# Constant matmul products in the waits between two stages, and small operations of the cross step moved from VectorE to ScalarE and GpSimd

## The chip, the cores and the metric

The kernel runs on one core of a Trainium2 chip. The core has five engines: TensorE (PE, matrix products into PSUM), VectorE (DVE), ScalarE (ACT), GpSimd (POOL, which reads and writes SBUF only) and SyncE (SP, which here issues DMAs). Each works through its own instructions in order; semaphores tie them together. The metric is the device time of one execution in microseconds (us), as the median of several.

## The reference

A post-norm decoder layer on x (32 x 256 x 256) with a context of 32 x 77 x 256, in float32:

```python
x = layernorm(x + attention(x, Wq, Wkv, Wo))            # 16 heads of 64
x = layernorm(x + cross(x, ctx, w_cq, w_c, w_q, W_l))   # c = x[b], q = ctx[b]
x = layernorm(x + tree_ffn(x))                          # depth 8, 256 leaves
```

The cross stage, which the change touches, computes for each of the 32 batches

```python
s = (c @ w_c + b_c)[:, None] + (q @ w_q + b_q)[None, :] + (c * w_cq) @ q.T + b_cq
a = softmax(s, axis=1);  c2q = a @ q
b = softmax(max(s, axis=1));  q2c = b @ c
z = concat([c, c2q, c * c2q, c * q2c]) @ W_l.T + b_l
```

and the tree stage 255 sigmoid gates, the 256 leaf probabilities as products along the tree, and their product with the leaf values and an output matrix.

## The kernel before

There are two blocks, each with one hand-ordered instruction list per engine and a barrier in between. The first, `attention`, goes through the tokens in 64 tiles of 128 and stores y_rows to HBM. Its last product on PE is `project_out(NT - 1)` (L435); DVE's norm of that tile, and SP's last stores, follow.

The second, `cross_and_tree`, is a software pipeline over the 32 batches: `for t in STEPS`, t from -2 to 34. In step t, PE does (L991 to L1013) `project(t, 0)` into z_ps, `turn_a_and_spread_max(t+1)` (L913), `turn_leaves(t-2)`, `turn_y2(t-1)`, `attend(t+1)` (L938), `project(t, 1)`, `turn_c(t+2)` (L947), `gate(t-1)`, `scores(t+2)` (L968) and `tree_out(t-2)`. So batch b's scores are made in step b-2, its attention in step b-1, its z and the second norm in step b, its gates in step b+1, its leaves' product in step b+2 and the third norm (DVE, POOL) in step b+3. Matrix operands are split into a high and a low part (c_hi and c_lo, u, w, we), the high one rounded by ACT and the low one subtracted by DVE or POOL, and three products stand for one; the rest of the products are plain float32. In the trace a plain float32 product shows as two MATMUL rows.

What the change and the prediction speak of:

- `scores` (L968): s_ps gets q @ w_q by two products of wq_rows (w_q spread over 128 columns, made once in `cross_constants`, L704) with qT (L974), then c times g_mat (L978). g_mat is qT scaled by ACT (`tilt`, L1017).
- DVE `row_max` (L1133): neg_smax, then smax (L1139), which PE transposes in `turn_a_and_spread_max`. ACT makes a_sb from s_ps and neg_smax (L1085), and scales it (L1093).
- q2 (L1173): q2_raw times 1/ebsum, on DVE. ACT scales w4 with it (w4q, L1054), POOL adds w1_id (we, L1238), ACT rounds it (we_hi, L1066), POOL subtracts (we_lo, L1247).
- The second norm: DVE statistics (L1183, L1187), veps[0] = variance + EPS (L1190, DVE), the power -1/2 on POOL (rstd[0], L1242), the shift -mean*rstd on DVE (L1217), y2 on ACT (L1078). The first product of `project(t+1, 0)` waits for y2 of t. The third norm: veps[1] (L1206, DVE), rstd[1] (L1254) and y3 (L1259) on POOL.
- POOL's order in a step (L1231 on): c_lo (L1235), we, rstd[0], w_lo (L1245), we_lo, rstd[1], y3.
- `project(t, 0)` (L896) needs u_hi and u_lo first, w_lo after seven products, c_lo and we_lo after thirteen.
- SP's `load_qT(b)` (L852) waits for scores(b-2) and g_mat(b-2).

Of the kernel before, what the change touches and what calls it, by code (L numbers as in the profile page):

```python
# [35 lines left out]
W23_AT, LEAF_AT = BT, 2 * BT  # L36
TAIL = NT - BT
# [42 lines left out]
def decoder_layer(nc, xT, x_rows, ctx_in, ctxT, Wq, Wkv, Wo, w_cq, b_cq, w_c, b_c, w_q, b_q, WlT, b_l, fWq, routersT,  # L80
                  leafT, WoutT, Wout_b, out):
    with ExitStack() as top:
# [16 lines left out]
        cst["wq_rows"] = sb("wq_rows", [P, KT, P])  # L99
# [11 lines left out]
def attention(nc, sem, xT, x_rows, Wq, Wkv, Wo, small, big, cst, y_rows, y_stored):  # L111
    with ExitStack() as ctx:
# [78 lines left out]
        with nc.allow_non_contiguous_dma("small vectors"), nc.Block() as block:  # L191
# [72 lines left out]
            def _(pe):  # L264
# [170 lines left out]
                project_out(NT - 1)  # L435

# [237 lines left out]
            def _(pool):  # L674
# [24 lines left out]
                def cross_constants():  # L699
                    pool.wait_ge(small_in, NSMALL)  # L700
                    for k in range(KT):
                        part = cst["w1_id"][:, k, k * P:(k + 1) * P]
                        chain(pool.tensor_tensor(part, part, ident[:], ALU.add))
                    for k in range(KT):  # L704
                        chain(pool.tensor_scalar(cst["wq_rows"][:, k, :], cst["ones"][:], cst["vec3"][:, 2, k:k + 1], None,
                                                 ALU.mult))
# [42 lines left out]
def cross_and_tree(nc, sem, ctx_in, ctxT, cst, y_rows, y_stored, out):  # L749
    with ExitStack() as ctx:  # L750
# [15 lines left out]
        g_mat = sb("g_mat", [P, KT, NQ])  # L766
        c_nat = [sb(f"c_nat{u}", [P, CT, D]) for u in range(2)]
# [57 lines left out]
        z_done = [sem(f"z_done{ct}") for ct in range(CT)]  # L825
        z_stats_done, z_mean_done, z_var_done = sem("z_stats_done"), sem("z_mean_done"), sem("z_var_done")
# [18 lines left out]
        with nc.Block() as block:  # L845
            @block.sync
            def _(sp):
# [4 lines left out]
                def load_qT(b):  # L852
                    after(sp, scores_done, b - 2)
# [32 lines left out]
            def _(pe):  # L886
# [81 lines left out]
                def scores(t):  # L968
# [4 lines left out]
                    for k in range(KT):  # L973
                        pe.matmul(s_ps, cst["wq_rows"][:, k, :], qT[t % 2][:, k, :].unsqueeze(1).broadcast_to([P, CT, NQ]),  # L974
                                  start=(k == 0), stop=False)
# [14 lines left out]

                for t in STEPS:  # L991
                    if live(t):
                        project(t, 0)
                    if live(t + 1):
                        turn_a_and_spread_max(t + 1)
# [4 lines left out]
                    if live(t - 1) and t < L:  # L1000
                        turn_y2(t - 1)
                    if live(t + 1):
# [5 lines left out]
                    if live(t - 1):  # L1008
                        gate(t - 1)
                    if live(t + 2):  # L1010
# [5 lines left out]
            def _(act):  # L1016
# [14 lines left out]
                for t in STEPS:  # L1031
# [15 lines left out]
                    if live(t + 1):  # L1047
                        after(act, c2q_done, t + 1)
                        after(act, z_done[1], t - 1)
                        act.activation(u_r[(t + 1) % 2][0][:], c2q_ps[:], ACT.Copy).then_inc(u_hi_done, 1)  # L1050
                        after(act, q2_done, t + 1)
# [12 lines left out]
                    if live(t + 1):  # L1064
                        after(act, we_done, t + 1)
                        act.activation(we_r[(t + 1) % 2][0][:], we32[:], ACT.Copy).then_inc(we_hi_done, 1)  # L1066
                    if live(t - 1):
# [5 lines left out]
                    if live(t):  # L1073
# [6 lines left out]
                        ins.then_inc(y2_done, 1)  # L1080
                    if live(t + 2):
                        after(act, neg_smax_done, t + 2)
                        after(act, turned_done, t + 1)
                        for ct in range(CT):
# [14 lines left out]
            def _(dve):  # L1099
# [33 lines left out]
                def row_max(t):  # L1133
# [3 lines left out]
                    after(dve, neg_smax_done, t)  # L1137
                    after(dve, turned_done, t - 1)
                    dve.tensor_scalar(smax[:], neg_smax[:], -1.0, const[:], ALU.mult, ALU.add).then_inc(smax_done, 1)  # L1139
# [5 lines left out]
                for t in STEPS:  # L1145
# [17 lines left out]
                    if live(t + 1):  # L1163
                        after(dve, b_exp_done, t + 1)
                        for k in range(KT):
# [4 lines left out]
                        after(dve, eb_inv_done, t + 1)  # L1170
                        after(dve, q2_sum_done, t + 1)
                        after(dve, w4_scaled, t)
                        dve.tensor_scalar(q2[:], q2_raw[:], ebinv[:], None, ALU.mult).then_inc(q2_done, 1)  # L1173
# [7 lines left out]
                    if live(t):  # L1181
# [7 lines left out]
                        dve.wait_ge(z_mean_done, t + 1)  # L1189
                        dve.tensor_scalar(veps[0][:], mv[0][:, :, 1], EPS, None, ALU.add).then_inc(z_var_done, 1)  # L1190
                    if live(t + 1):
                        dve.tensor_tensor(u_r[v_][1][:], c2q_ps[:], f(u_r[v_][0][:]), ALU.subtract).then_inc(u_lo_done, 1)
                    if live(t - 3):
# [10 lines left out]
                        after(dve, r3_mean_done, b)  # L1204
                        after(dve, r3_rstd_done, b - 1)
                        dve.tensor_scalar(veps[1][:], mv[n][:, :, 1], EPS, None, ALU.add).then_inc(r3_var_done, 1)  # L1206
# [23 lines left out]
            def _(pool):  # L1230
                for t in STEPS:  # L1231
# [11 lines left out]
                    if live(t + 1):  # L1243
                        after(pool, w_hi_done, t + 1)
                        pool.tensor_tensor(w_r[v_][1][:], w32[:], f(w_r[v_][0][:]), ALU.subtract).then_inc(w_lo_done, 1)  # L1245
                        after(pool, we_hi_done, t + 1)
                        pool.tensor_tensor(we_r[v_][1][:], we32[:], f(we_r[v_][0][:]), ALU.subtract).then_inc(we_lo_done, 1)  # L1247
                    if live(t - 3):
# [59 lines left out]
```

## Time and profile before

| | |
|---|---|
| median of 3 runs | 1311.78 us (1311.44 to 1312.06) |
| the profiled execution | 1312.08 us |
| its span, first to last instruction | 1310.3 us |
| mean granted clock of TensorE | 0.986 |

The profile comes from one execution. A row of its timeline has the start in us from the span's start, the duration, the engine and the line, the operation with output and inputs, their sizes, and in brackets the idle time of the engine just ahead of it and what ended it. PEld is PE's weight load. A merged row (x2 and more) runs from the first to the last of its instructions. Consecutive operations of one engine may overlap by some hundredths of a microsecond, so distances are taken from start to start.

### The profile page before, as it was taken

The numbers are of one execution on the slowest core, as the hardware profiler recorded it, in microseconds if no ns is written. First come the engines' busy times: TensorE is split into PE (matmuls) and PEld (weight loads), VectorE is DVE, ScalarE is ACT, GpSimd is POOL, SyncE is SP. The second block draws the span as 40 slices with busy tenths as digits, with TensorE's granted clock in tenths as the row PEclk, the third lists the DMA queues.
The fourth block names the chain that finished last, engine by engine and source line by source line (L and its number), as shares of the span: only waits on it lengthen the run. The fifth ranks groups of instructions, "written<-read, shape, count | busy, mean of one in ns | idle before, by whom it ended". The sixth has DMA issues, their size and how long they took to land. (4 is left out here: it accounts for less than half of the span.)

```text
span 1310.3 us, 44455 instructions
## 1 busy us (share of the span) xinstructions
PE 1269.2 (97%) x19170; PEld 1119.3 (85%) x19170; DVE 940.3 (72%) x2163; ACT 578.0 (44%) x1181; POOL 432.1 (33%) x418
## 2 busy tenths in 40 slices
PE   9999999999999999999999999995899999999996
PEld 7878888888888888888888888884799999999995
DVE  5666666666666666666666666684499999999996
ACT  5323332333223233332332323221688888888782
POOL 0121220211112112111111111110457887777775
PEclk9999999999999999999999999998799999999998
DMA  6001111011010110101111110011112112222211
GB/s 201 11 18 40 46 35 43 18 38 39 19 43 18 36 42 19 39 22 34 32 30 36 26 34 22 23 51 52 39 38 63 57 54 62 64 64 64 65 41 41
DMA packets 57545, 56.16 MB, mean 43 GB/s; under 512 B 9315, under 2 KB 51718, under 8 KB 57350
## 3 DMA queue, kind: packets, MB, share of 16 engines
q1 hardware_dynamic: 57062, 52.80, 13.8%
q8 instruction: 152, 2.49, 0.8%
q10 hardware_dynamic: 288, 0.52, 0.1%
q14 instruction: 43, 0.35, 0.1%
HBM read 36.51 MB, written 16.78 MB: 41 GB/s over the span
## 5 line engine op out<-in xcount | busy, mean ns | idle before, releaser
L696 POOL TENSOR_TENSOR prob<-prob,rowinv 128x512 f32<-128x512 f32 x64 | 67.4, 1054 | 511.2 <-DVE rowinv L568 511.2
L575 DVE STREAM_TRANSPOSE probT<-prob 32x512 f32<-32x512 f32 x256 | 180.0, 703 | 40.3 <-POOL prob L696 37.7
L288 PE MATMUL proj_ps<-xT_hi,w_hi 128*128 128x512 f32 x512 | 207.8, 406 | 0.9 <-DVE qT L540 0.6
L288 PE MATMUL proj_ps<-xT_hi,w_lo 128*128 128x512 f32 x512 | 200.4, 391 | 0.1
L288 PE MATMUL proj_ps<-xT_lo,w_hi 128*128 128x512 f32 x512 | 199.7, 390 | 0.0
L373 PE MATMUL o_ps<-wo_hi,vecT_hi 128*128 128x256 f32 x512 | 143.4, 280 | 2.8 <-DVE vecT_lo L634 2.8
L373 PE MATMUL o_ps<-wo_hi,vecT_lo 128*128 128x256 f32 x512 | 143.1, 280 | 0.0
L373 PE MATMUL o_ps<-wo_lo,vecT_hi 128*128 128x256 f32 x512 | 142.9, 279 | 0.0
L471 ACT ACTIVATE prob<-prob 128x512 f32<-128x512 f32 x64 | 40.4, 632 | 224.8 <-DVE prob L559 224.8
L554 DVE TENSOR_REDUCE rowmax<-score_ps 128x16 f32<-128x512 f32 x64 | 44.3, 692 | 111.8 <-PE score_ps L342 111.7
L501 ACT ACTIVATE vecT_hi<-vecT_ps 128x1024 fp32r<-128x1024 f32 x64 | 65.7, 1027 | 119.2 <-PE vecT_ps L357 118.9
L288 PEld LDWEIGHTS proj_ps<-xT_hi,w_lo 128*128 128x128 f32 x512 | 96.1, 188 | 22.4 <-DVE w_lo L616 0.4
L691 POOL TENSOR_TENSOR rstd<-veps,neg_half 128x1 f32<-128x1 f32 x64 | 35.3, 551 | 239.1 <-DVE veps L590 239.1
L288 PEld LDWEIGHTS proj_ps<-xT_hi,w_hi 128*128 128x128 f32 x512 | 96.0, 188 | 20.8 <-DVE qT L540 1.0
L288 PEld LDWEIGHTS proj_ps<-xT_lo,w_hi 128*128 128x128 f32 x512 | 96.3, 188 | 17.0 <-DVE xT_lo L609 0.4
L450 ACT ACTIVATE qT<-proj_ps 128x512 f32<-128x512 f32 x95 | 56.4, 593 | 122.6 <-PE proj_ps L288 122.6
L325 PE MATMUL proj_ps<-w_hi,xT_hi 128*128 128x512 f32 x256 | 106.9, 417 | 0.9 <-DVE v L540 0.7
L450 ACT ACTIVATE kT<-proj_ps 128x512 f32<-128x512 f32 x96 | 56.9, 593 | 109.3 <-PE proj_ps L288 109.3
L634 DVE TENSOR_TENSOR vecT_lo<-vecT_ps,vecT_hi 128x1024 fp32r<-128x1024 f32 x64 | 78.4, 1225 | 31.9 <-ACT vecT_hi L501 31.9
L373 PEld LDWEIGHTS o_ps<-wo_hi,vecT_hi 128*128 128x128 f32 x512 | 95.8, 187 | 6.0 <-DVE vecT_lo L634 3.6
L325 PE MATMUL proj_ps<-w_hi,xT_lo 128*128 128x512 f32 x256 | 100.3, 392 | 0.0
L325 PE MATMUL proj_ps<-w_lo,xT_hi 128*128 128x512 f32 x256 | 100.2, 391 | 0.0
(171 smaller groups left out, 3342.0 us busy)
## 6 DMA issues: line engine op xcount, KB each, us to landing
x_res<-in_x_rows_dram SPq DMA_DIRECT2D x64, 128.0 KB, 2.1
y_rows<-y_nat SPq DMA_DIRECT2D x256, 32.0 KB, 1.6
c_nat<-y_rows SPq DMA_DIRECT2D x32, 256.0 KB, 2.8
out_dram<-y SPq DMA_DIRECT2D x64, 128.0 KB, 1.8
x_cols<-in_xT_dram SPq DMA_DIRECT2D x15, 512.0 KB, 4.2
cqT<-in_ctxT_dram SPq DMA_DIRECT2D x32, 77.0 KB, 2.4
q_nat<-in_ctx_dram SPq DMA_DIRECT2D x32, 77.0 KB
qT<-in_L_attn_Wkv_dram SPq DMA_DIRECT2D x2, 512.0 KB, 7.5
```

Source lines behind the costliest of these rows:

```text
L288: ins = pe.matmul(dst[:], w[:, j, k, cols], t[:, k, :], start=(m == 0), stop=(m == 5))
L325: ins = pe.matmul(dst[:], t[:, k, toks], w[:, 2, k, cols], start=(m == 0), stop=(m == 5))
L373: ins = pe.matmul(o_ps, t[:, c, :], w[:, c, :], start=(m == 0), stop=(m == 3 * HC - 1))
L450: act.activation(dst, proj_ps[bank_of(n)][:], ACT.Copy).then_inc(evac[bank_of(n)], 1)
L471: act.activation(prob[:], prob[:], ACT.Exp, scale=SCORE_SCALE).then_inc(exp_done, 1)
L501: act.activation(vecT_hi[:].rearrange("q c (p t) -> q p c t", p=2), vecT_ps[:].rearrange("q p (c t) -> q p c t", c=HC), ACT.Copy).then_inc ...
L554: dve.tensor_reduce(rowmax[:].rearrange("p (r n) -> p r n", r=2), s_view, AX.X, ALU.max)\
L575: ins = dve.transpose(probT[b * L:(b + 1) * L, :, (b % 2) * L:(b % 2 + 1) * L], prob[b * L:(b + 1) * L, :, :])
L634: dve.tensor_tensor(vecT_lo[:].rearrange("q c (p t) -> q p c t", p=2), vecT_ps[:].rearrange("q p (c t) -> q p c t", c=HC), f(vecT_hi[:]).r ...
L691: pool.tensor_tensor(rstd[:], veps[:], neg_half[:, 0:1], ALU.pow).then_inc(rstd_done, 1)
L696: pool.tensor_tensor(prob[:], prob[:], rowinv[:].unsqueeze(2).broadcast_to([P, NH, L]), ALU.mult).then_inc(prob_done, 1)
```

## The change

1. Products of the constant matrix `ones` with itself, whose result nobody reads: 14 at the end of attention on PE (into vecT_ps), 14 ahead of the cross steps (place "y"), 6 ahead of `turn_a_and_spread_max(0)` ("a"), 1 ahead of `attend(0)` ("u"), 2 ahead of each of `scores(0)` and `scores(1)` ("c"), and 2 ahead of `project(0, 0)` ("z"), all into out_ps.
2. q @ w_q: POOL multiplies qT by w_q (q_scaled) and adds its two halves (q_sum); PE makes one product of `ones` with q_sum instead of two. wq_rows and its set-up go.
3. q2, smax, veps[0] and veps[1] are computed by ACT instead of DVE: q2 ahead of w4q, veps[0] behind we_hi, veps[1] behind y2, smax ahead of the exponentials of a_sb.
4. POOL's w_lo waits for the shift of its step.

```diff
+END_PRODUCTS = 14
+FILL_PRODUCTS = {"y": 14, "c": 2, "a": 6, "u": 1, "z": 2}
...
-        cst["wq_rows"] = sb("wq_rows", [P, KT, P])
+        cst["eps"] = sb("eps", [P, 1])
...
                 project_out(NT - 1)
+                for _ in range(END_PRODUCTS):
+                    pe.matmul(vecT_ps[:, 0, 0:P], cst["ones"][:], cst["ones"][:], start=True, stop=True)
...
                 def load_qT(b):
-                    after(sp, scores_done, b - 2)
+                    after(sp, wq_q_done, b - 2)
...
-                    for k in range(KT):
-                        pe.matmul(s_ps, cst["wq_rows"][:, k, :], qT[t % 2][:, k, :].unsqueeze(1).broadcast_to([P, CT, NQ]),
-                                  start=(k == 0), stop=False)
+                    after(pe, wq_q_done, t)
+                    pe.matmul(s_ps, cst["ones"][:], q_sum[:].unsqueeze(1).broadcast_to([P, CT, NQ]), start=True, stop=False)
...
+                def constant_products(place):
+                    for _ in range(FILL_PRODUCTS[place]):
+                        pe.matmul(out_ps[:, 0, 0:P], cst["ones"][:], cst["ones"][:], start=True, stop=True)
+
+                constant_products("y")
                 for t in STEPS:
+                    if t == 0:
+                        constant_products("z")
                     if live(t):
                         project(t, 0)
+                    if t == -1:
+                        constant_products("a")
...
+                    if t == -1:
+                        constant_products("u")
                     if live(t + 1):
                         attend(t + 1)
...
+                    if t < 0:
+                        constant_products("c")
                     if live(t + 2):
                         scores(t + 2)
...
                         act.activation(u_r[(t + 1) % 2][0][:], c2q_ps[:], ACT.Copy).then_inc(u_hi_done, 1)
+                        after(act, q2_sum_done, t + 1)
+                        after(act, eb_inv_done, t + 1)
+                        after(act, w4_scaled, t)
+                        act.activation(q2[:], q2_raw[:], ACT.Copy, scale=ebinv[:]).then_inc(q2_done, 1)
                         after(act, q2_done, t + 1)
...
                         act.activation(we_r[(t + 1) % 2][0][:], we32[:], ACT.Copy).then_inc(we_hi_done, 1)
+                    if live(t):
+                        act.wait_ge(z_mean_done, t + 1)
+                        after(act, z_rstd_done, t - 1)
+                        act.activation(veps[0][:], mv[0][:, :, 1], ACT.Identity, bias=cst["eps"][:]).then_inc(z_var_done, 1)
...
                         ins.then_inc(y2_done, 1)
+                    if live(t - 3):
+                        after(act, r3_mean_done, t - 3)
+                        after(act, r3_rstd_done, t - 4)
+                        act.activation(veps[1][:], mv[1 + (t - 3) % 2][:, :, 1], ACT.Identity, bias=cst["eps"][:])\
+                            .then_inc(r3_var_done, 1)
                     if live(t + 2):
                         after(act, neg_smax_done, t + 2)
                         after(act, turned_done, t + 1)
+                        act.activation(smax[:], neg_smax[:], ACT.Identity, scale=-1.0, bias=const[:]).then_inc(smax_done, 1)
...
             def _(pool):
+                def weigh_q(t):
+                    pool.wait_ge(qT_in[t % 2], 16 * (t // 2 + 1))
+                    after(pool, scores_done, t - 1)
+                    pool.tensor_tensor(q_scaled[:], qT[t % 2][:], vec3[:, 2, :].unsqueeze(2).broadcast_to([P, KT, NQ]),
+                                       ALU.mult).then_inc(q_scaled_done, 1)
+                    after(pool, q_scaled_done, t)
+                    pool.tensor_tensor(q_sum[:], q_scaled[:, 0, :], q_scaled[:, 1, :], ALU.add).then_inc(wq_q_done, 1)
+
+                weigh_q(0)
...
                         after(pool, w_hi_done, t + 1)
+                        if live(t):
+                            after(pool, z_shift_done, t)
                         pool.tensor_tensor(w_r[v_][1][:], w32[:], f(w_r[v_][0][:]), ALU.subtract).then_inc(w_lo_done, 1)
...
+                    if live(t + 3):
+                        weigh_q(t + 3)
```

The four DVE instructions of point 3 go (L1139, L1173, L1190, L1206). DVE's L1166 gets a wait for q2 of the batch before.

## Rows read from the trace of the kernel before

**Rows 1.** The page: busy time and share of each engine.
```profile
PE 1269.2 (97%) x19170; PEld 1119.3 (85%) x19170; DVE 940.3 (72%) x2163; ACT 578.0 (44%) x1181; POOL 432.1 (33%) x418
```
**Rows 2.** Windows: length, busy PE, PEld, DVE, ACT, POOL, clock, DMA share, GB/s.
```profile
901.90:951.20 49.30, 31.11 (x181) 28.02 (x181) 19.64 (x56) 24.46 (x65) 16.92 (x15) 0.72 0.19 52
...
962.88:1269.80 306.92, 306.07 (x2528) 302.71 (x2527) 285.40 (x942) 250.75 (x644) 239.80 (x213) 1.00 0.19 58
```
**Rows 3.** Timeline of the ramp between the stages, PE and SP.
```profile
906.55 0.83 SPq L855 DMA_DIRECT2D cqT<-in_ctxT_dram  x2
911.13 1.11 PE L955 MATMUL turned_ps<-ident,c_nat 128*128 128x128 f32 x4 [9.27 <-DMA c_nat<-y_rows]
912.93 1.39 PE L974 MATMUL sa_ps<-cqT,wq_rows 128*128 128x154 f32 x4 [0.69 <-ACT c L1063]
914.12 1.83 PE L978 MATMUL sa_ps<-g_mat,c 128*128 128x77 f32 x8
918.12 0.71 PE L917 MATMUL sa_ps<-ident,a_sb 128*77 128x128 f32 x2 [2.18 <-ACT a_sb L1093]
919.73 2.08 PE L944 MATMUL c2q_ps<-aT,q_nat 77*128 77x256 f32 x4 [0.47 <-ACT aT L1037]
924.44 1.40 PE L974 MATMUL sa_ps<-cqT,wq_rows 128*128 128x154 f32 x4 [1.78 <-ACT c L1063]
938.68 0.58 PE L891 MATMUL z_ps<-w_hi,u_hi 128*128 128x256 f32 x1 [1.55 <-ACT y L1078]
```
**Rows 4.** Window of 2 us where the clock has fallen a second time.
```profile
938.00:940.00 2.00, 1.32 (x6) 1.32 (x7) 0.97 (x2) 2.00 (x9) 0.94 (x2) 0.58 0.17 39
```
**Rows 5.** Timeline of a steady step, PE: the products of scores.
```profile
1016.71 0.69 PE L974 MATMUL sa_ps<-cqT,wq_rows 128*128 128x154 f32 x4
1017.24 1.01 PE L978 MATMUL sa_ps<-g_mat,c 128*128 128x77 f32 x8
```
**Rows 6.** Groups by line and shape, 1000 to 1200 us: busy us, mean ns, idle before.
```profile
...
L1085 ACT ACTIVATE a_sb<-sa_ps,neg_smax 128x77 f32<-128x77 f32 x34 | 10.7, 329 | 0.0
...
L1139 DVE TENSOR_SCALAR smax<-neg_smax,const 128x2 f32<-128x2 f32 x17 | 14.2, 836 | 0.7
...
L1217 DVE SCALAR_TENSOR_TENSOR shift<-mv,rstd 128x2 f32<-128x2 f32 x17 | 2.5, 148 | 0.0
```
**Rows 7.** Timeline of the one steady step that ran 1.1 us longer.
```profile
1234.46 1.29 POOL L1247 TENSOR_TENSOR we_lo<-we,we_hi 128x512 fp32r<-128x512 f32 x1
1234.49 1.28 DVE L1217 SCALAR_TENSOR_TENSOR shift<-mv,rstd 128x2 f32<-128x2 f32 x1
```
**Rows 8.** Timeline of a steady step: POOL's, then two of ACT's.
```profile
1014.85 1.29 POOL L1238 TENSOR_TENSOR we<-w4q,w_id 128x512 f32<-128x512 f32 x1 [2.10 <-ACT w4q L1054]
1016.25 0.71 POOL L1242 TENSOR_TENSOR rstd<-veps,neg_half 128x2 f32<-128x2 f32 x1
1016.92 1.28 POOL L1245 TENSOR_TENSOR w_lo<-w,w_hi 128x512 fp32r<-128x512 f32 x1
1018.15 1.29 POOL L1247 TENSOR_TENSOR we_lo<-we,we_hi 128x512 fp32r<-128x512 f32 x1
...
1020.20 2.69 POOL L1259 TENSOR_SCALAR y<-r,mv,rstd 128x256 f32<-128x256 f32 x2
1022.86 1.27 POOL L1235 TENSOR_TENSOR c_lo<-c,c_hi 128x512 fp32r<-128x512 f32 x1
...
1016.17 0.63 ACT L1066 ACTIVATE we_hi<-we 128x512 fp32r<-128x512 f32 x1
...
1018.32 1.02 ACT L1078 ACTIVATE y<-z_ps,shift,rstd 128x256 f32<-128x256 f32 x2 [0.49 <-DVE shift L1217]
```
**Rows 9.** POOL: two groups of attention by shape, then y3 in the drain.
```profile
L696 POOL TENSOR_TENSOR prob<-prob,rowinv 128x512 f32<-128x512 f32 x64 | 67.4, 1054 | 511.2 <-DVE rowinv L568 511.2
L705 POOL TENSOR_SCALAR wq_rows<-ones,vec 128x128 f32<-128x128 f32 x2 | 1.2, 607 | 0.2
...
1303.02 2.43 POOL L1259 TENSOR_SCALAR y<-r,mv,rstd 128x256 f32<-128x256 f32 x2
```

More of the change, by code:

```diff
@@ L699, in cross_constants @@
                 def cross_constants():
+                    chain(pool.memset(cst["eps"][:], EPS))
                     pool.wait_ge(small_in, NSMALL)
@@ L703, in cross_constants @@
                         chain(pool.tensor_tensor(part, part, ident[:], ALU.add))
-                    for k in range(KT):
-                        chain(pool.tensor_scalar(cst["wq_rows"][:, k, :], cst["ones"][:], cst["vec3"][:, 2, k:k + 1], None,
-                                                 ALU.mult))
                     chain(pool.tensor_tensor(cst["const"][:], cst["consts"][:, 0:1], cst["consts"][:, 1:2], ALU.add))
@@ L766, in cross_and_tree @@
         g_mat = sb("g_mat", [P, KT, NQ])
+        q_scaled = sb("q_scaled", [P, KT, NQ])
+        q_sum = sb("q_sum", [P, NQ])
         c_nat = [sb(f"c_nat{u}", [P, CT, D]) for u in range(2)]
@@ L825, in cross_and_tree @@
         z_done = [sem(f"z_done{ct}") for ct in range(CT)]
+        q_scaled_done, wq_q_done = sem("q_scaled_done"), sem("wq_q_done")
         z_stats_done, z_mean_done, z_var_done = sem("z_stats_done"), sem("z_mean_done"), sem("z_var_done")
@@ L972, in scores @@
                     after(pe, q2_sum_done, t - 1)
-                    for k in range(KT):
-                        pe.matmul(s_ps, cst["wq_rows"][:, k, :], qT[t % 2][:, k, :].unsqueeze(1).broadcast_to([P, CT, NQ]),
-                                  start=(k == 0), stop=False)
+                    after(pe, wq_q_done, t)
+                    pe.matmul(s_ps, cst["ones"][:], q_sum[:].unsqueeze(1).broadcast_to([P, CT, NQ]), start=True, stop=False)
                     for ct in range(CT):
@@ L1136, in row_max @@
                     dve.tensor_reduce(neg_smax[:], s_ps, AX.X, ALU.max, negate=True).then_inc(neg_smax_done, 1)
-                    after(dve, neg_smax_done, t)
-                    after(dve, turned_done, t - 1)
-                    dve.tensor_scalar(smax[:], neg_smax[:], -1.0, const[:], ALU.mult, ALU.add).then_inc(smax_done, 1)
                 def rest_of_y2(t):
@@ L1164, in _ @@
                         after(dve, b_exp_done, t + 1)
+                        after(dve, q2_done, t)
                         for k in range(KT):
@@ L1169, in _ @@
                         dve.reciprocal(ebinv[:], ebsum[:]).then_inc(eb_inv_done, 1)
[L1170 to L1173, printed above, removed]
                     if live(t - 1) and t < L:
@@ L1188, in _ @@
                         ins.then_inc(z_mean_done, 1)
-                        dve.wait_ge(z_mean_done, t + 1)
-                        dve.tensor_scalar(veps[0][:], mv[0][:, :, 1], EPS, None, ALU.add).then_inc(z_var_done, 1)
                     if live(t + 1):
@@ L1203, in _ @@
                         ins.then_inc(r3_mean_done, 1)
-                        after(dve, r3_mean_done, b)
-                        after(dve, r3_rstd_done, b - 1)
-                        dve.tensor_scalar(veps[1][:], mv[n][:, :, 1], EPS, None, ALU.add).then_inc(r3_var_done, 1)
                         if b == L - 1:
```

## The prediction

> **What bounds the kernel now.** I first read the busy shares: TensorE (PE) 97%, VectorE (DVE) 72%, ScalarE (ACT) 44%, GpSimd (POOL) 33% [rows 1]. Such shares mix stages, so the windows come next. Up to 901.9 us runs attention, where the change only adds and drops set-up on POOL, so I leave it as it is. From 901.9 to 951.2 PE works for 31.1 of 49.3 us at a mean clock of 0.72: the ramp between the stages. From 962.88 to 1269.80 PE works for 306.07 of 306.92 us, in 27 steps of 306.92/27 = 11.37 us each: the steady part, held by PE, with DVE at 93%. The last 34 us are a drain [rows 2].
>
> The ramp's own rows [rows 3] show PE waiting 9.27 us for c_nat, then 0.69, 2.18, 0.47 and 1.78 us for ACT's results, and 1.55 us for y2. A mean clock of 0.72 over 49.3 us is 27.6 us at half of it, 1.2 of 2.4 GHz. Most of that lies between the long wait and project(0,0): the two products of L974 there took 1.19 us [rows 3] and in the steady part 0.53 [rows 5]. Another piece follows the wait of 1.55 [rows 4]. So the clock is down each time after PE has stood idle, and the ramp's products run at twice their warm time on a path where everything waits for everything.
>
> **The change, part by part.** All is summed against the profiled execution, 1312.08 us (span 1310.3 and 1.8 around it), which is 0.3 over the median.
>
> *Constant products.* Their price comes from L974, the same kind with 154 columns: 914.12 - 912.93 = 1.19 us for two at the low clock [rows 3] and 1017.24 - 1016.71 = 0.53 at the full one [rows 5]. Times 128/154 that is 0.49 and 0.22 each; I take 0.23. The 14 at the end run from 901.9 to 905.1. SP still stores y_rows until its first load of this stage at 906.55 [rows 3], which hides them. The 14 ahead of the cross stage run from 906.5 to 909.7 under the wait for c_nat, which ends at 911.1. If the clock has fallen meanwhile they take 6.8 us, end at 913.3 and cost 2.2. The 2, 6 and 1 ("c", "a", "u") take 0.46, 1.4 and 0.23 us inside waits of 0.69, 2.18 and 0.47: nothing, as long as those waits last. The 2 of "z" stand where PE now goes on without a wait: +0.46.
>
> What they buy, if the clock stays up from 911 on: turn_c(0) 1.11 to 0.6 us, scores(0) from 912.93 to 915.95 = 3.0 us against 1.6 warm and 1.35 with one product less, and turn_a's transposes 1.1 us, of which half goes. That is -0.5, -1.7, -0.5 (the last is an estimate, half of turn_a's cold products). Attend's saving is hidden by the chain through neg_m, the exponential and q2, of which I count -0.3; scores(1) gives another -1.7. With smax ahead of the exponentials (+0.2) and "z", project(0,0) starts 3.9 earlier, and with its own cold start gone (-0.5) step 0 is 4.4 ahead. From t = 0 on, y2 of steps 0 and 1 comes 0.3 earlier in all, and step 2, which has no y3 on POOL yet and took from 951.20, the end of the ramp's window, to 962.88, the start of the steady one, 11.7 [rows 2], drops to about PE's 11.1: -0.6. **Ramp: -5.3.** The low stretch after 938 holds 1.3 us of work in its first window [rows 4] and about as much after it; half of that, 1.35, is what it costs. Nothing is put into the wait ahead of it, so I keep it, and let it go in the low bound.
>
> *One product for w_q instead of two.* By the same 0.53 us, one less saves 0.265 us per step [rows 5]. PE alone would then need 11.10 us.
>
> *Four small operations from DVE to ACT.* DVE's smax took 0.84 us in the mean for 128x2 elements [rows 6]; with it and the three others gone DVE, so far at 93%, gets slack of over 0.84 us per step. PE did not wait for it, so by itself that is worth nothing. On ACT I price each at 0.27, from the 128x77 exponential's 0.33 less 75 columns at under 1 ns [rows 6]; ACT, with 250.75/27 = 9.3 us busy per step [rows 2], then holds 10.4 of 11.3. What is queued behind them: q2 stands ahead of w4q (+0.12 there), veps0 stands behind we_hi, and smax and veps1 ahead of the exponentials, whose a_sb is then done about 0.2 us before turn_a wants it. Nothing on PE, but tight.
>
> The Trainium skill ("ScalarE: Activation LUTs", Rules for kernel authors) budgets about 0.3 us and 0.83 ns per element for an ACTIVATE; with 0.30 in place of 0.27 POOL's step below is 0.03 longer, 0.8 us in all. No row of before has a 128x2 ACTIVATE.
>
> *w_lo behind the shift.* The shift takes 0.15 us in the mean [rows 6]. Once it began 0.03 after POOL's we_lo and took 1.28 [rows 7]; PE's idle time in the steady windows, 0.85 us, is that step's [rows 2]. Now POOL holds nothing while the shift runs: **-1.1** (1.28 less 0.15), and y2 of a step comes 0.2 earlier from we (2.23 to veps' end, 0.71 for the power, 0.25 for the shift: 3.2 instead of 1018.32 - 1014.85 = 3.47 [rows 8]), which PE needs, as it arrives 0.27 earlier.
>
> By the Trainium skill ("SBUF — State Buffer", Who interferes with whom) a DVE instruction with two SBUF inputs, such as the shift, is blocked for the whole of a POOL instruction that began first. The 1.28 us agrees. By that page the move would pay in each step where the two collide.
>
> *POOL's new step, the main doubt.* POOL had 2.10 us idle ahead of we in each step [rows 8]. The change fills it from two sides: waits (veps0 now follows we_hi, w_lo follows the shift) and weigh_q. From the start of we: we_hi 1.32, veps0 0.55 + 0.27, hand-over 0.09, power 0.71, shift with hand-overs 0.31: w_lo starts at 3.25. Then start to start: w_lo to we_lo 1.23, we_lo 1.25, weigh_q 0.9, rstd1 to y3 0.80 (together with we_lo 1020.20 - 1018.15 = 2.05), y3 to c_lo 2.66, c_lo 1.25. Sum 11.34; with y3 as in the drain (2.43 instead of 2.69 [rows 9]) it is 11.1. I take **11.30**, so POOL and no longer PE sets the step. weigh_q is bounded below by the rate of L696 (1.05 us for 512 columns, broadcast operand) and above by L705's (0.61 for 128 columns): 154 and 77 columns and one hand-over of 0.1 give 0.6 to 1.2 [rows 9]. I take 0.9, the middle: the first operation has L696's form, a broadcast operand, and the second is short, where a fixed part weighs most. **Steady: 27 x (11.30 - 11.367) = -1.8.**
>
> *Drain:* last y2 0.2 earlier, last veps1 on ACT 0.1 later: 0. SP's load of cqT waits for an earlier event than before; w_q's set-up on POOL is off the path.
>
> Sum: -5.3 ("z" included) - 1.1 - 1.8 = -8.2; 1312.08 - 8.2 = 1303.9, as a median **1303.5 us**.
>
> **Rivals.**
> (a) *PE stays the bound*, y3 and weigh_q being at their lower prices: 27 x 0.265 = 7.2 instead of 1.8, 1298.2; without the low clock after 938, 1296.8. For: y3 of 2.43 in the drain and DVE's lighter load. Against: the sum above.
> (b) *The clock is not held.* PE still idles 1.4 us on each side of the first 14 products, and a wait of 1.55 after one of 0.69 was enough to lose the clock at 938. The ramp then gives -0.6 to -3.2 instead of -5.3: 1305.7 to 1308.3.
> (c) *Slower: POOL's step passes the old one.* With weigh_q at 1.2 POOL's step is 11.6, and if DVE's freer engine collides with y3 and w_lo by another 0.2, 11.8: 27 x 0.43 = +11.7, less 6.4 of ramp and shift: 1317. It decides from 11.70 on, where the ramp is eaten and 0.2% more. In between, 11.51 to 11.70, the whole is no change.
> (d) *The change does not do what it says*: products too few to hold the clock and POOL at its old 11.37: 1309 to 1311.
>
> **How the numbers follow.** My case has 0.40, (a) 0.22, (b) 0.18, (c) 0.06, (d) with the in-between of (c) 0.14. A measurement here can tell about 0.2%, 2.6 us, from no change. The forecast, (a), most of (b) are faster: 0.83; same 0.11; slower 0.06. The range runs from (a) with half of the second clock loss, 1297, to the upper end of (b) and the edge of "same", 1309.
>
> **What would show it.** PE's granted clock 1.00 from 901.9 to 928, and project(0,0) starting near 923.3 instead of 927.2 (the start of scores(1), 924.44, and its 3 us). In the steady part: L974's successor one product of 0.27; no shift over 0.3 us; POOL idle only at two places, ahead of the power and of w_lo, with none left ahead of we, and a step near 11.3. If POOL still idles ahead of we and PE doesn't, (a) holds. If PE shows waits for w_lo or we_lo and a step over 11.4, (c). If ACT's aT comes late and PE waits ahead of attend, my ACT prices were too low. A half clock between 911 and 925 would show (b).

## The result and the profile after

The changed kernel takes 1304.94 us (median of five, 1303.41 to 1306.51) against 1311.78 before (1311.44 to 1312.96): ratio 0.9944, 95% interval 0.993 to 0.9958. The forecast was 1303.5 in 1297 to 1309. The profiled execution took 1306.51, the longest of the five, with a span of 1304.6 against 1310.3.

The page after, busy shares, to be set beside [rows 1]:

```profile
PE 1274.3 (98%) x19188; PEld 1122.8 (86%) x19188; DVE 878.5 (67%) x2035; ACT 601.8 (46%) x1309; POOL 456.2 (35%) x481
```

Most of this document goes by four pieces of a span, read off PE's timeline between the starts of products: **A**, from the first product of attention's last output projection (into o_ps) to the bias product of project(0,0), the seventh of that call; **B**, from there to that of project(3,0); **C**, the mean of the 28 steps from there to project(31,0); **D**, from there to the end of the span. What lies ahead of A is attention, which ends between 897.3 and 899.9 in the fourteen profiled executions and explains nothing here.

| | A | B | C | D | span |
|---|---|---|---|---|---|
| before | 29.62 | 35.03 | 11.418 | 27.18 | 1310.3 |
| after | 26.55 | 35.17 | 11.304 | 28.16 | 1304.6 |

So: A -3.07, B +0.14, C 28 x -0.114 = -3.2, D +0.98, attention -0.57; together -5.7.

The ramp after, PE's timeline, beside [rows 3]:

```profile
901.13 3.29 PE L439 MATMUL vecT_ps<-ones 128*128 128x128 f32 x28
906.01 3.36 PE L997 MATMUL out_ps<-ones 128*128 128x128 f32 x28 [1.59 <-PEq L193]
910.56 0.66 PE L960 MATMUL turned_ps<-ident,c_nat 128*128 128x128 f32 x4 [1.19 <-DMA c_nat<-y_rows]
...
911.90 0.53 PE L979 MATMUL sa_ps<-q_sum,ones 128*128 128x154 f32 x2 [0.24 <-ACT c L1084]
...
921.12 0.53 PE L979 MATMUL sa_ps<-q_sum,ones 128*128 128x154 f32 x2 [2.32 <-ACT c L1084]
...
922.53 1.14 PE L997 MATMUL out_ps<-ones 128*128 128x128 f32 x4
...
935.27 0.39 PE L896 MATMUL z_ps<-w_hi,u_hi 128*128 128x256 f32 x1 [1.67 <-ACT y L1103]
```

and its windows (length, busy PE, PEld, DVE, ACT, POOL, granted clock, DMA share, GB/s), the last of them the steady part and the drain:

```profile
911.00:922.00 11.00, 7.21 (x54) 6.30 (x52) 2.96 (x10) 7.51 (x21) 3.90 (x5) 1.00 0.22 71
922.00:926.00 4.00, 4.00 (x23) 4.00 (x23) 0.48 (x2) 2.68 (x11) 3.84 (x5) 0.57 0.00 0
...
934.00:938.00 4.00, 2.73 (x14) 2.73 (x15) 0.56 (x3) 3.51 (x12) 3.61 (x5) 0.72 0.03 7
938.00:942.00 4.00, 3.97 (x26) 3.63 (x25) 1.54 (x5) 1.66 (x5) 0.85 (x1) 0.85 0.00 0
971.19:1265.14 293.95, 293.95 (x2395) 288.23 (x2393) 226.37 (x806) 261.92 (x731) 255.60 (x261) 1.00 0.20 61
1288.00:1304.00 16.00, 7.15 (x36) 6.44 (x35) 8.04 (x27) 2.27 (x6) 7.47 (x8) 0.61 0.19 66
```

The clock is now up through the long wait and through scores(0), whose second part takes 1.01 instead of 1.83. It falls again at 922, inside scores(1), behind a wait of which 2.32 are empty (the two products of "c" fill only its first 0.6 and are done at 918.8), and near 936, behind the wait of 1.67 for y2(0). In the drain it is at 0.61 from 1288 on; there gate(31) ran at half clock.

POOL's steady step after, beside [rows 8]:

```profile
1010.02 1.30 POOL L1264 TENSOR_TENSOR c_lo<-c,c_hi 128x512 fp32r<-128x512 f32 x1
1011.35 1.29 POOL L1267 TENSOR_TENSOR we<-w4q,w_id 128x512 f32<-128x512 f32 x1
1013.57 0.71 POOL L1271 TENSOR_TENSOR rstd<-veps,neg_half 128x2 f32<-128x2 f32 x1 [0.93 <-ACT veps L1091]
1014.62 1.30 POOL L1276 TENSOR_TENSOR w_lo<-w,w_hi 128x512 fp32r<-128x512 f32 x1 [0.34 <-DVE shift L1237]
1015.88 1.29 POOL L1278 TENSOR_TENSOR we_lo<-we,we_hi 128x512 fp32r<-128x512 f32 x1
1017.13 0.45 POOL L1254 TENSOR_TENSOR q_scaled<-cqT,vec 128x154 f32<-128x154 f32 x1
1017.66 0.32 POOL L1257 TENSOR_TENSOR q_sum<-q_scaled 128x77 f32<-128x77 f32 x1
1017.93 0.89 POOL L1287 TENSOR_TENSOR rstd<-veps,neg_half 128x2 f32<-128x2 f32 x1
1018.92 2.44 POOL L1292 TENSOR_SCALAR y<-r,mv,rstd 128x256 f32<-128x256 f32 x2
```

The two places of idleness that the prediction named are there, ahead of the power and of w_lo, none ahead of we, and a step is 11.30. It looks as if POOL's own order set it, and the page's chain that ended last says so too ("POOL 19%", PE 2%). Runs 4 and 5 say otherwise.

And PE's timeline where that step's we_lo arrives:

```profile
1016.98 0.28 PE L896 MATMUL z_ps<-w_lo,w_hi 128*128 128x256 f32 x1
1017.10 0.28 PE L896 MATMUL z_ps<-w_hi,w_lo 128*128 128x256 f32 x1
1017.32 0.36 PE L896 MATMUL z_ps<-we_hi,c_hi 128*128 128x256 f32 x1
1017.51 0.28 PE L896 MATMUL z_ps<-we_lo,c_hi 128*128 128x256 f32 x1
```

Products here start 0.12 apart, but 0.22 and 0.19 around the one that waits for we_lo, whose end is at 1017.17. Another such place, 0.18 long, is the first product of project(t, 0), behind y2. PE is shown 100% busy, and yet waits for 0.23 in each step (0.10, 0.07 and 0.06 over the usual 0.12): so small a wait appears in no bracket.

### The profile page after: what moved, and what is told of

It reads as the page before. It is cut to its first block and busy times, and to the rows that moved or that the text cites. A ratio compares the mean times of both kernels' runs of the same rounds, so it can differ in the third digit from the quotient of the medians.

```text
span 1304.6 us, 44648 instructions
## 1 busy us (share of the span) xinstructions
PE 1274.3 (98%) x19188; PEld 1122.8 (86%) x19188; DVE 878.5 (67%) x2035; ACT 601.8 (46%) x1309; POOL 456.2 (35%) x481
## 3 DMA queue, kind: packets, MB, share of 16 engines
q8 instruction: 152, 2.49, 0.8%
```

## The experiments

Twelve kernels ran in three groups of four, each group against its own runs of the kernel before. These have medians of 1313.45 (runs 1 to 4), 1313.62 (5 to 8) and 1312.09 (9 to 12), where the result above has 1311.78, so kernels of different groups are compared by their ratios or by pieces of the span, not by their microseconds. In each expectation "theory" is the explanation that was held and "rival" the one it was set against. L numbers in rows are those of the kernel they come from.

| run | A | B | C | D | span | ratio to before |
|---|---|---|---|---|---|---|
| products alone | 27.13 | 33.65 | 11.417 | 27.92 | 1308.3 | 0.9986 (0.9977 to 0.9995) |
| no products | 29.78 | 34.51 | 11.302 | 27.21 | 1306.3 | 0.9962 (0.9949 to 0.9974) |
| two products for w_q | 28.09 | 34.61 | 11.363 | 27.23 | 1306.9 | 0.9967 (0.9956 to 0.9979) |
| weigh_q on DVE | 26.83 | 35.33 | 11.294 | 28.07 | 1304.7 | 0.9942 (0.9928 to 0.9955) |
| q_sum twice | 26.11 | 35.65 | 11.477 | 27.21 | 1307.6 | 0.9976 (0.9967 to 0.9985) |
| w_lo at once | 26.87 | 39.13 | 12.229 | 26.62 | 1333.9 | 1.0185 (1.0171 to 1.0199) |
| veps0 on DVE | 27.05 | 34.14 | 11.084 | 27.22 | 1297.6 | 0.9886 (0.9872 to 0.9899) |
| products moved | 25.34 | 33.74 | 11.303 | 28.09 | 1302.1 | 0.9926 (0.9912 to 0.9939) |
| w_lo's wait alone | 29.89 | 34.02 | 11.543 | 28.05 | 1313.8 | 1.0019 (1.0009 to 1.0028) |
| veps0 and products | 26.03 | 32.16 | 11.088 | 27.13 | 1294.2 | 0.9872 (0.9858 to 0.9887) |
| and the drain | 26.47 | 32.18 | 11.085 | 26.73 | 1294.3 | 0.9865 (0.985 to 0.988) |
| small operations on DVE | 26.15 | 32.35 | 12.177 | 28.93 | 1326.9 | 1.0132 (1.0114 to 1.015) |

**1. The products alone**, in the kernel before.

> The kernel before with the constant products alone. Theory (the products buy the start of the cross stage, POOL's order buys the rest): project(0,0) near 924.9 on the clock of the kernel before, 3.4 earlier than its 928.39, the steady step unchanged at 11.365 with its one long shift of over 1 us still there, total near 1308.7, 3 below before. Rival (the products buy nothing, and the ramp's gain comes from the work moved off DVE): within 0.5 of before, 1311.8, with scores(0) at the low clock.

Measured 1311.22 us, ratio 0.9986: 2.2 less than its own runs of before, where 3 was expected, at the edge of the interval. A is 2.49 shorter (3.4 expected), B 1.38, C is as before, with the step of 12.49 still in it; but D is 0.74 longer, and attention happened to end 1.15 later. The theory holds in A, B and C, and the rival (within 0.5) falls.

**2. The changed kernel without them.**

```diff
-END_PRODUCTS = 14
-FILL_PRODUCTS = {"y": 14, "c": 2, "a": 6, "u": 1, "z": 2}
+END_PRODUCTS = 0
+FILL_PRODUCTS = {"y": 0, "c": 0, "a": 0, "u": 0, "z": 0}
```

> The changed kernel without the constant products. Theory: the steady step stays at 11.31, the start of the cross stage goes back to the low clock from the wait for c_nat on, and project(0,0) comes 3 later, total near 1308, which is 3 above the changed kernel. Rival (the products buy nothing): the changed kernel's 1305. The two products of z cost up to 1.1 at the low clock, so the loss may be 1 smaller.

Measured 1308.07, ratio 0.9962. A is 3.23 longer (the clock is 0.50 from 911 to 930), but B is 0.66 and D 0.95 shorter. The products pay 3.2 at the start of the stage and, as placed, 1.7 in the span; by the ratios, of different groups, the changed kernel's 0.9944 is better by 0.0018, 2.4 us, and the intervals touch.

What B and D differ by is in part chance. The first two windows are of the changed kernel, the last two of this run, at the same places: behind the wait for y2(0), and at gate(31).

```profile
931.00:950.00 19.00, 15.31 (x108) 14.36 (x107) 8.24 (x32) 14.49 (x42) 11.50 (x13) 0.91 0.15 42
1287.00:1289.30 2.30, 2.30 (x13) 2.30 (x13) 2.09 (x6) 0.60 (x1) 1.44 (x2) 0.57 0.00 0
...
931.00:950.00 19.00, 15.38 (x117) 14.08 (x114) 8.90 (x32) 14.54 (x39) 8.86 (x10) 1.00 0.17 46
1289.70:1291.20 1.50, 1.50 (x13) 1.50 (x14) 1.32 (x3) 0.58 (x1) 1.37 (x2) 1.00 0.00 0
```

The waits for y2(0) are 1.67 and 1.70, and only behind the shorter one did the clock fall; runs 1 and 3 kept it there too (waits of 1.54 and 1.43), the kernel before lost it (1.55). The drain has the same instructions in both, and gate(31) takes 2.22 from its first to its last product in the changed kernel and 1.37 here. Runs 1, 4 and 8 have it slow as well (D of 27.9 to 28.1), the kernel before and runs 3, 5 and 7 fast (27.2). So neither low stretch follows from the change by anything that these runs show, and single profiles can't price it to better than about 1 us.

**3. Two products for w_q again, no weigh_q.** wq_rows and its set-up come back.

```diff
-                    after(pe, wq_q_done, t)
-                    pe.matmul(s_ps, cst["ones"][:], q_sum[:]..., start=True, stop=False)
+                    for k in range(KT):
+                        pe.matmul(s_ps, cst["wq_rows"][:, k, :], qT[t % 2][:, k, :]..., start=(k == 0), stop=False)
```

> The changed kernel with w_q's two products back on PE and no weigh_q on POOL. Theory (POOL's order is 11.30 long, of which weigh_q is 0.80): POOL needs 10.5 and is idle again ahead of we, PE sets the step at its old 11.37, total 28 x 0.06 = 1.7 above the changed kernel, 1306.6. Rival (PE's 11.37 came partly from its waits on POOL and DVE, which the moved small operations remove): a step under 11.33 and a total at or under the changed kernel's 1305.

Measured 1308.46, ratio 0.9967; steps of 11.363, and POOL idle 0.93 ahead of we: the theory's. The product that is saved is worth 0.265 on PE and only 0.06 in the step. The rest of the span is no evidence for it: A is 1.54 longer (the clock had fallen ahead of scores(1), which took 2.81 from its start to the next product, 1.41 in the changed kernel), B 0.56 and D 0.93 shorter.

**4. weigh_q on DVE.** POOL's two operations become two of DVE's, 0.29 each, between the first and the last levels of the tree.

```diff
-                    pool.tensor_tensor(q_scaled[:], qT..., ALU.mult).then_inc(q_scaled_done, 1)
-                    pool.tensor_tensor(q_sum[:], q_scaled[:, 0, :], q_scaled[:, 1, :], ALU.add).then_inc(wq_q_done, 1)
+                    dve.tensor_scalar(q_scaled, qT[t % 2][:, 0, :], vec3[:, 2, 0:1], None, ALU.mult)...
+                    dve.scalar_tensor_tensor(q_sum[:], qT[t % 2][:, 1, :], vec3[:, 2, 1:2], q_scaled, ALU.mult, ALU.add)...
```

> The changed kernel with weigh_q on DVE, between the first and the last levels of the tree, through the free half of gate_ps. Theory (POOL's order sets the changed kernel's step): POOL falls to 10.5, PE without a wait sets the step at 11.10 to 11.15, 28 x 0.18 = 5 less than the changed kernel, near 1300. Rival 1 (PE or the chain through ACT sets 11.31 whatever POOL does): within 0.5 of 1305. Rival 2 (two more DVE operations, blocked by POOL's, delay the tree): a step over 11.35, 1306 or more.

Measured 1305.8, ratio 0.9942 (0.9944 with weigh_q on POOL): **the theory falls**, the first rival holds. Its POOL rows:

```profile
1021.18 1.30 POOL L1266 TENSOR_TENSOR c_lo<-c,c_hi 128x512 fp32r<-128x512 f32 x1
1023.32 1.29 POOL L1269 TENSOR_TENSOR we<-w4q,w_id 128x512 f32<-128x512 f32 x1 [0.84 <-ACT w4q L1075]
1025.54 0.71 POOL L1273 TENSOR_TENSOR rstd<-veps,neg_half 128x2 f32<-128x2 f32 x1 [0.93 <-ACT veps L1091]
1026.59 1.29 POOL L1278 TENSOR_TENSOR w_lo<-w,w_hi 128x512 fp32r<-128x512 f32 x1 [0.34 <-DVE shift L1246]
1027.83 1.29 POOL L1280 TENSOR_TENSOR we_lo<-we,we_hi 128x512 fp32r<-128x512 f32 x1
```

POOL got 0.84 of idle time ahead of we and the step stayed at 11.28. From we to PE's product behind we_lo it is 5.97 in the changed kernel (1011.35 to 1017.32), and from that product over the transposes, aT, attend, q2_raw, q2 and w4q to the next we 5.33 (1017.32 to 1022.65): 11.30. This **loop of waits**, which comes back to where it began one step later, sets the step. In the changed kernel POOL's own order happens to be nearly as long: w4q is ready at 1022.58, where c_lo ends too, so that the profile can name either.

**5. q_sum computed twice on POOL**, the extra one into a tile that nobody reads.

```diff
+                    pool.tensor_tensor(q_more[:], q_scaled[:, 0, :], q_scaled[:, 1, :], ALU.add)
```

> The changed kernel with weigh_q's addition done twice on POOL, 0.32 to 0.41 more. After the run with weigh_q on DVE, two loops of nearly the same length are in question: POOL's own order, 11.30, and a loop of waits through w4q, we, veps0, the power, the shift, w_lo and we_lo back to PE, 11.28. Theory (both close, POOL's order the longer by a hair): the step grows by the whole of it, to 11.6 to 11.7, total near 1314. Rival (only the loop of waits counts and POOL has slack that its rows hide): a step of 11.30 to 11.35, total 1305 to 1307.

Measured 1309.65, steps of 11.49. weigh_q grew from 0.80 to 1.27 start to start, the power behind it shrank from 0.99 to 0.80: 0.28 more work, of which 0.19 reached the step. So POOL's order was about 0.09 short of binding; 0.07 of it can be seen between the starts of c_lo and we, 1.33 in the changed kernel and 1.25 here. Neither side had this number: the theory has the whole of the added work in the step, the rival none. Why the power takes 0.19 more behind q_sum alone (runs 5 and 4, and the kernel before, show 0.69 to 0.71 for it, the changed kernel 0.89) stays open.

**6. w_lo straight behind the power**, with the rest of the change.

```diff
-                        if live(t):
-                            after(pool, z_shift_done, t)
```

> The changed kernel with w_lo again straight behind the power, not behind the shift. The wait of 0.34 goes from POOL's order and from the loop of waits alike. Theory: the step falls by 0.20 or less to PE's 11.1 in steps where the shift slips in first, and is 1 longer in each step where the shift begins behind w_lo; as in the kernel before that is rare (one step in 28), so 1300 to 1301. Rival (POOL and DVE now meet in every step, as the power's end releases both at once): shifts of 1.2 to 1.3 in many steps, y2 late, a step of 11.3 or more, 1305 to 1312.

Measured 1337.21, ratio 1.0185, the slowest of all: the rival's mechanism, and far past its price. POOL and DVE in one step:

```profile
1132.94 1.29 POOL L1274 TENSOR_TENSOR w_lo<-w,w_hi 128x512 fp32r<-128x512 f32 x1
1133.01 1.24 DVE L1237 SCALAR_TENSOR_TENSOR shift<-mv,rstd 128x2 f32<-128x2 f32 x1 [0.67 <-POOL rstd L1271]
```

All 28 shifts between 960 and 1300 took 1.24 in the mean, and ended with w_lo. In the kernel before, DVE was so late that the shift began at the seam between w_lo and we_lo and took 0.15, but for one that began 0.03 behind the seam [rows 7] and three in the first steps (936.36, 948.84 and 960.15, of 1.22 to 1.23). With DVE relieved it is ready at the power's end, the very moment at which w_lo starts. The step grows by 0.92.

**7. veps0 back on DVE.**

```diff
-                        act.wait_ge(z_mean_done, t + 1)
-                        after(act, z_rstd_done, t - 1)
-                        act.activation(veps[0][:], mv[0][:, :, 1], ACT.Identity, bias=cst["eps"][:]).then_inc(z_var_done, 1)
...
+                        dve.wait_ge(z_mean_done, t + 1)
+                        dve.tensor_scalar(veps[0][:], mv[0][:, :, 1], EPS, None, ALU.add).then_inc(z_var_done, 1)
```

> The changed kernel with veps0 back on DVE, so that POOL's power no longer waits 0.93 for ACT's we_hi and veps0. Theory (this wait lies in POOL's order and in the loop of waits, and PE waits at the end of both for w_lo and we_lo): POOL's cycle falls to about 10.7, PE's two small waits (0.23 in all) go, step 11.07 to 11.10, total 28 x 0.2 = 6 below the changed kernel, near 1299. Rival (the small operation on DVE is blocked by POOL's we or c_lo, as the 0.84 in the mean of the old smax was): the power is as late as now, the step stays at 11.30, 1305.

Measured 1298.86, ratio 0.9886, C 11.084, most steps 11.07. The theory's numbers came out, though the two small waits of PE are for y2 and we_lo, not w_lo. POOL's rows:

```profile
1021.94 1.29 POOL L1265 TENSOR_TENSOR we<-w4q,w_id 128x512 f32<-128x512 f32 x1
1023.34 0.71 POOL L1269 TENSOR_TENSOR rstd<-veps,neg_half 128x2 f32<-128x2 f32 x1
1024.98 1.30 POOL L1274 TENSOR_TENSOR w_lo<-w,w_hi 128x512 fp32r<-128x512 f32 x1 [0.93 <-DVE shift L1235]
```

The power follows we at once. The wait moved ahead of w_lo, as the shift stands behind other DVE work, but from we to w_lo it is 3.04 instead of 3.27. That is 0.23, as much as PE's small waits. PE in this step:

```profile
1027.60 0.28 PE L896 MATMUL z_ps<-w_hi,w_lo 128*128 128x256 f32 x1
1027.72 0.32 PE L896 MATMUL z_ps<-we_hi,c_hi 128*128 128x256 f32 x1
1027.88 0.28 PE L896 MATMUL z_ps<-we_lo,c_hi 128*128 128x256 f32 x1
1027.99 0.28 PE L896 MATMUL z_ps<-we_hi,c_lo 128*128 128x256 f32 x1
```

The distances are 0.12, 0.16 and 0.11: of the waits 0.04 is left, 0.02 in the median of the steps. PE itself now sets the step, with the loop of waits just behind it.

**8. More products, where the clock was lost.**

```diff
-FILL_PRODUCTS = {"y": 14, "c": 2, "a": 6, "u": 1, "z": 2}
+FILL_PRODUCTS = {"y": 18, "c": 2, "c1": 9, "a": 9, "u": 1, "z": 0, "u0": 2, "p1": 7, "p2": 5}
```

"c1" stands ahead of scores(1), "u0" ahead of attend(1), "p1" and "p2" ahead of project(1,0) and project(2,0).

> The changed kernel with its constant products placed where its clock was still lost: 18 ahead of the stage in place of 14, 9 ahead of exponential's wait in place of 6, 9 in the wait of 2.3 ahead of scores(1), 2 ahead of attend(1), 7 and 5 ahead of project(1,0) and project(2,0), none ahead of project(0,0). Theory (each low stretch of the ramp follows one of these waits): granted clock 1.00 from 901 to 950, project(0,0) 1 earlier, steps 0 and 1 1 to 1.5 shorter together, total 2 to 2.5 below the changed kernel. Rival (the clock falls whatever fills the waits, or the products run past their waits): within 0.5 of it.

Measured 1303.81, ratio 0.9926. All windows from 901 to 950 now show 1.00; two of them:

```profile
922.00:926.00 4.00, 4.00 (x33) 3.77 (x33) 0.77 (x3) 3.05 (x11) 3.92 (x6) 1.00 0.00 0
...
934.00:938.00 4.00, 3.87 (x30) 3.41 (x29) 0.74 (x3) 3.08 (x12) 3.76 (x5) 1.00 0.01 2
```

A is 1.21 and B 1.43 shorter than in the changed kernel, 2.6 in all, and the span 2.5: the theory's, and by the ratios 0.0018, 2.4 us, though the intervals overlap. Where the products go decides what they are worth.

**9. w_lo's wait alone**, in the kernel before (the lines of run 6, added).

> The kernel before with w_lo behind the shift and nothing else of the change. In the kernel before the shift comes late in DVE's order, 3.3 after we begins, at the seam between w_lo and we_lo, so w_lo moves 1.1 to 1.4 later and POOL's idle 2.09 ahead of we shrinks by as much. Theory (the wait is free while POOL has that slack, and we_lo ends just ahead of PE's first product with it): steps of 11.37 as before, the three longer ones (11.52, 11.55, 12.49) gone, total 1 to 1.5 below before, ratio 0.999. Rival (we_lo comes too late for PE): steps over 11.45, total 2 or more above before.

Measured 1314.7, ratio 1.0019: the rival, at 11.54 in most steps where the kernel before has 11.37. By groups over 1000 to 1200 us:

```profile
L1139 DVE TENSOR_SCALAR smax<-neg_smax,const 128x2 f32<-128x2 f32 x17 | 17.4, 1021 | 0.7
L1173 DVE TENSOR_SCALAR q<-q_raw,ebinv 128x2 f32<-128x2 f32 x18 | 10.3, 570 | 0.6
```

smax takes 1.02 instead of 0.84 [rows 6], and q2, 0.23 in the kernel before, 0.57. POOL's later order lets q2, smax and POOL's long operations meet more often, and PE, which waits for y2T_lo behind q2, loses 0.11 there in each step. It isn't only we_lo that comes later.

**10. and 11. The last versions.** Run 10 joins 7 and 8 (5 and 4 products at "p1" and "p2"). Run 11 has products in the drain too:

```diff
+TAIL_PRODUCTS = {"turn_y2": 2, "turn_leaves": 4, "last_leaves": 8, "last_out": 6}
```

> veps0 on DVE together with the products placed where the clock was lost (5 and 4 ahead of project(1,0) and project(2,0), as y2 comes earlier here). Theory (ramp and step add up): steady step 11.07, project(0,0) 1.2 earlier from the first product of o_ps than in the changed kernel, granted clock 1.00 from 901 to 950, total 2 to 2.5 below the run with veps0 on DVE alone, 1296 to 1297, ratio near 0.9865. Rival (with PE ahead the leaves of the tree are late in the first steps, so that the held clock is waited away): no less than 1298.5.

Measured 1295.57, ratio 0.9872. It adds up less than expected by the ratio (7 alone has 0.9886, and the intervals overlap) and more by the pieces: A 1.02 and B 1.98 shorter than in run 7. (Against the changed kernel A is 0.52 shorter, where 1.2 was expected.) Of the rival's waits for the leaves there is one, 0.27, in step 3.

> The kernel of the run beside it with constant products in the drain as well: 2 ahead of the last turn_y2, 4 ahead of turn_leaves(30), 8 ahead of turn_leaves(31), 6 ahead of tree_out(31). There 13 us of the drain run at half clock, with some 5 of PE's own work in them. Theory (the clock falls in those waits): it stays 1.00 to the end, gate(31), turn_leaves(31) and tree_out(31) take 2 to 2.5 less together, total 2 below the run beside it, ratio near 0.985. Rival (the products run past their waits, or the drain's end is set by DVE and the stores): within 0.5 of it.

Measured 1294.49, ratio 0.9865, not to be told from run 10. The clock is held,

```profile
1276.00:1290.00 14.00, 12.40 (x100) 11.47 (x99) 10.08 (x31) 3.46 (x8) 9.66 (x9) 1.00 0.12 39
```

and the last out_ps product starts 1.1 sooner after project(31,0), but D is only 0.40 shorter: most of it is lost behind PE, where DVE, POOL and the stores end the kernel. Either is faster than both kernels, by 1.1 to 1.5% against before.

**12. All four small operations on DVE**, the rest as in the changed kernel.

> The changed kernel with all four small operations back on DVE, so that of the change the products, weigh_q on POOL, the one product less and w_lo's wait are left. It is set beside the run with veps0 alone on DVE (11.07). Theory (the relief of DVE is what lets the shift come early, and smax on DVE is blocked by w_lo): the shift begins about 3.2 after we instead of 2.8, smax takes 0.8 to 1.3, the step is 11.3 to 11.5, 1305 to 1310. Rival (only veps0's place counts, and the other three on ACT buy nothing): 11.07 and 1299.

Measured 1329.67, ratio 1.0132, C 12.177, most steps 12.37. The direction is the theory's, the size none's, and it isn't smax that decides:

```profile
1006.60 2.43 POOL L1291 TENSOR_SCALAR y<-r,mv,rstd 128x256 f32<-128x256 f32 x2
...
1008.93 1.39 DVE L1192 TENSOR_SCALAR q<-q_raw,ebinv 128x2 f32<-128x2 f32 x1
...
1009.00 1.29 POOL L1263 TENSOR_TENSOR c_lo<-c,c_hi 128x512 fp32r<-128x512 f32 x1
...
1010.36 0.91 ACT L1071 ACTIVATE w4q<-w,q 128x256 f32<-128x256 f32 x2 [1.49 <-DVE q L1192]
...
1011.34 1.31 POOL L1266 TENSOR_TENSOR we<-w4q,w_id 128x512 f32<-128x512 f32 x1 [1.04 <-ACT w4q L1071]
```

q2 meets c_lo, takes 1.39 here and 1.29 in the mean from 1000 to 1200 us, and lies in the loop of waits. A step in which it does so is 1.1 longer; in the few where it doesn't, the step is 11.27. No run moved q2 by itself.

## Why the prediction was right, and where it wasn't

The number came close, 1.4 above the forecast, but by terms that missed on both sides: less from the ramp, a little more from the steps for another reason than the one given, and a drain that was slow in the profiled execution.

**The ramp, -5.3: mis-sized.** A and B give -2.9. The first part held: clock 1.00 from 901 to 922, and project(0,0) at 923.33 where "near 923.3" was forecast, though 0.57 of that is attention's. The step that failed is that the clock "stays up from 911 on". The wait ahead of scores(1) was treated like that ahead of scores(0), with two products; with the clock up PE reaches it earlier, and behind these two it still grew from 1.78 [rows 3] to 2.32. The clock fell 1.0 after scores(1) had begun. So scores(1) gave 1.3 instead of 1.7 (from its start to the next product 2.75 before and 1.41 now; the forecast had gone by row ends, 3.0), and by chance even that, as in runs 1 and 3 it was cold from within 0.1 of its start. "z" ran cold (0.80 instead of 0.46 up to the next product), project(0,0) took 1.42 up to its bias product, 0.22 more than before where 0.5 less was forecast, and B got nothing of the -0.9 forecast for steps 0 to 2 (step 2, taken as 11.7 between two window ends, is 11.44 between bias products before and 11.25 now). Rival (b), "the clock is not held" (-0.6 to -3.2), describes the ramp better than the forecast did, and its sign, a half clock between 911 and 925, is there from 922 on. Run 8 shows the missing part: 2.6.

**The second low stretch, near 936**, was kept by the forecast at its cost of 1.35, and it is there. Run 2 shows that it need not be, behind a wait just as long.

**One product less, 0.265 per step on PE: right**, and run 7 shows PE, nearly without waits, at 11.07 where 11.10 was forecast.

**POOL's new step, 11.30: the number right, the cause not.** Its terms, with what was measured behind each, were 3.25 from we to w_lo (3.27), weigh_q 0.9 (0.80), rstd1 to y3 0.80 (0.99), y3 to c_lo 2.66 (2.41), c_lo 1.25 (1.33, of which 0.07 is slack). That they add up to 11.30 is luck: the misses cancel, and 11.30 was itself taken between sums of 11.34 and 11.1. Runs 4 and 5 show that "POOL, not PE, sets the step" is true only by 0.09: the loop of waits w4q, we, we_hi, veps0, power, shift, w_lo, we_lo, PE sets it. The prediction summed the order of one engine; it should have followed, besides, from we_lo on to the next we. Its sign for its own case, POOL idle at two places only and a step near 11.3, couldn't tell the two apart: both were seen, and the cause was the other. The gain came out all the same: 28 x 0.114 = 3.2 against 1.8 + 1.1.

**The small operations, "nothing on PE, by itself worth nothing", and w_lo behind the shift, "-1.1": the worst of its prices**, though the sum hid it. The one long shift of 1.1 did go, but each of the two parts without the other loses: the operations moved without the wait give a step 0.92 longer than the changed kernel's (run 6), the wait without the move costs 0.18 in most steps of the kernel before (run 9), and without the move but with weigh_q on POOL C is 0.87 above the changed kernel's (run 12, by its rows mostly q2). These are interactions through POOL's and DVE's meetings, and a sum of parts cannot hold them. ACT's price was right enough: a 128x2 ACTIVATE shows 0.28 to 0.30; behind smax and veps the next instruction starts after 0.19, behind q2, whose result w4q needs, after 0.33. Yet where it stands matters more: veps0 behind we_hi costs 0.23 per step, 6 us in all.

**The drain, 0: +1.0 in the profiled execution.** gate(31) ran at half clock there. By runs 2, 3, 5 and 7, whose drain takes 27.2 as before, this is not the change's doing, so the forecast of 0 stands; the median execution, 1.6 below the profiled one, may have missed it, which no trace shows.

**The hedges.** (a), PE as the bound, did not come, but its step is what one operation moved back gives (run 7). That run's 1298.86 lies near (a)'s 1298.2 by accident: its runs of before took 1313.62 and not 1311.78, and (a) counts a ramp that did not come.

## What to carry to other kernels

Where an engine has idle time on its own order, ask whether it lies in a loop of waits that comes back to the same instruction a step later: removing work from the engine gave nothing then (run 4), and computing one value of 0.3 us on an engine that has it ready earlier gave 6 us (run 7). Two engines that block each other make the worth of an edit depend on the others: cost pairs, not parts, wherever a relief makes an instruction start earlier. Constant products hold the clock only in the waits that they fill, and a held clock lengthens the next wait, so place them by the trace of the version that already has some. Where a low stretch falls, and whether it comes, can differ between kernels that are the same there: look at several profiles before a microsecond of it is put down to an edit.

## What the runs showed of the hardware

A DVE operation of 128x2 elements that lasts 0.13 to 0.23 alone (shift, q2) took 1.24 (shift beside w_lo, run 6), 1.15 and 1.29 in the mean (smax beside w_lo and q2 beside c_lo, run 12) when a POOL operation of 1.29 ran. The Trainium skill ("SBUF — State Buffer", Who interferes with whom) says that a DVE instruction with two SBUF inputs contends with a GpSimd instruction that reads SBUF, and that tensor_scalar can contend as well, in its modes with two ports; by its rule for these modes whoever issues first gets the shared pair for the whole instruction and the other waits. The rows agree: the shift has two SBUF inputs, smax and q2 are TENSOR_SCALAR, and each was held until POOL's instruction ended. Which of two issued first can't be read from the starts of their rows: q2 in run 12 begins 0.07 ahead of c_lo, but 0.10 before the end of POOL's y3, and ended only with c_lo.

The 0.29 of a single 128x2 ACTIVATE and the 0.19 after which the next begins are two prices. The Trainium skill ("ScalarE: Activation LUTs", Rules for kernel authors) budgets about 0.3 us per ACTIVATE and 0.83 ns per element; the rows of smax and veps agree with it for whoever waits for the result, and ACT's own queue is held for less, 0.19.
